# Feed-forward weights scaled ahead of an attention loop instead of being reloaded inside it

**Profiler page.** One profiled execution on the slowest core, in us unless ns is written; L12 is line 12 of the kernel. 1 busy time (PEld: TensorE's weight loads), 2 busy tenths in 40 slices (PEclk: granted clock), 3 DMA queues, 4 the chain that ended last, 5 costly groups with the idle time before them and its releaser, 6 DMA issues.

```text
span 242.9 us, 5536 instructions
## 1 busy us (share of the span) xinstructions
PE 181.7 (75%) x2077; PEld 122.0 (50%) x2082; DVE 167.2 (69%) x332; ACT 158.7 (65%) x265; POOL 149.1 (61%) x139
## 2 busy tenths in 40 slices
PE   0509699989347799499991996981988769759984
PEld 0108245544226677367661765660756535536663
DVE  3996298988967878267890585665786635778542
ACT  6435859794137588458992597594498968735860
POOL 8653039899836688458893566598289780754100
PEclk9986979999755579858998597696797979968999
DMA  7999905389999479995899699736040000011113
GB/s 146 330 393 294 217 20 166 104 164 182 257 191 144 126 188 231 189 169 140 203 192 241 190 188 179 139 93 134 0 96 5 1 3 0 0 43 46 63 66 130
DMA packets 33773, 34.41 MB, mean 142 GB/s; under 512 B 6460, under 2 KB 30164, under 8 KB 33620
## 3 DMA queue, kind: packets, MB, share of 16 engines
q1 hardware_dynamic: 33424, 33.85, 61.1%
q10 hardware_dynamic: 324, 0.22, 0.4%
HBM read 21.08 MB, written 8.39 MB: 121 GB/s over the span
## 4 chain that ended last, share of the span: by engine, by line
PE 29%; DVE 17%; ACT 14%; SPq 11%; POOL 11%; DMA 9%; issue 7%; ACTq 0%; POOLq 0%; DVEq 0%
DMA qk<-q_scr 6%; POOL rot_or_w L474 5%; PE ps L1266 5%; PE ps L1220 5%; PE ps L1349 4%; PE ps L1337 4%; SPq L327 3%; PE ps L1243 3%; ACT ctx_or_p L666 3%; DVE prod_or_out L884 3%; PE ps L1164 3%; POOL prod_or_out L512 3%; SPq L340 2%; DVE hl_or_h L899 2%; DMA qk<-mrow 2%
## 5 line engine op out<-in xcount | busy, mean ns | idle before, releaser
L914 DVE TENSOR_REDUCE nmax<-ps 128x8 f32<-128x512 f32 x64 | 42.7, 687 | 22.4 <-PE ps L1164 21.5
L666 ACT ACTIVATE ctx_or_p<-ps 128x512 f32<-128x512 f32 x64 | 37.4, 585 | 31.5 <-PE ps L1220 31.5
L512 POOL TENSOR_TENSOR proj_or_probs<-ctx_or_p,proj_or_probs 128x512 f16<-128x512 f32 x32 | 37.1, 1170 | 32.0 <-ACT proj_or_probs L679 31.9
L1220 PE MATMUL ps<-qk,k_st 97*64 97x192 f16 (+2 forms) x416 | 31.3, 274 | 16.1 <-DMA qk<-q_scr 11.7
L512 POOL TENSOR_TENSOR prod_or_out<-ctx_or_p,prod_or_out 128x512 f16<-128x512 f32 x32 | 37.2, 1171 | 8.5 <-ACT prod_or_out L679 8.2
L1164 PE MATMUL ps<-qk,q_st 96*64 96x192 f16 (+2 forms) x416 | 31.7, 276 | 10.6 <-DVE nmax L914 10.6
L474 POOL TENSOR_TENSOR rot_or_w<-prod_or_out 128x512 f32<-128x512 f32 x16 | 23.0, 1456 | 13.3 <-DVE prod_or_out L884 12.9
L1164 PEld LDWEIGHTS ps<-qk,q_st 96*64 96x64 f16 x416 | 20.1, 134 | 18.9 <-DVE nmax L914 9.9
L1220 PEld LDWEIGHTS ps<-qk,k_st 97*64 97x64 f16 x416 | 18.0, 128 | 22.5 <-DMA qk<-q_scr 12.7
L726 ACT ACTIVATE trig_or_ffn<-ps,b1u,sc 128x512 bf16<-128x512 f32 x32 | 23.3, 778 | 7.8 <-PE ps L1337 7.7
L1266 PE MATMUL ps<-wo,o_buf 128*128 128x256 f32 x64 | 23.3, 498 | 2.0 <-ACT o_buf L687 2.0
(11 more groups left out here) (120 smaller groups left out, 349.5 us busy)
## 6 DMA issues: line engine op xcount, KB each, us to landing
k_scr<-hl_or_h SPq DMA_DIRECT2D x12, 256.0 KB, 2.9
k_st<-k_scr SPq DMA_DIRECT2D x16, 176.0 KB, 3.8
qk<-q_scr SPq DMA_DIRECT2D x32, 88.0 KB, 4.1
xln_or_v<-v_all SPq DMA_DIRECT2D x16, 144.0 KB, 3.5
qk<-in_w SPq DMA_DIRECT2D x4, 512.0 KB, 10.2
trig_or_ffn<-in_w SPq DMA_DIRECT2D x8, 256.0 KB, 6.3
out_y<-prod_or_out SPq DMA_DIRECT2D x8, 256.0 KB, 2.1
x_sb<-in_x SPq DMA_DIRECT2D x1, 1536.0 KB, 9.3
```

The source lines that it names most:

```text
L512: nc.gpsimd.tensor_tensor(p_lo[ph % 2][:, cols], p32[:, g, :], p_hi[ph % 2][:, cols], ALU.subtract).then_inc(plo_ok, 1)
L666: nc.scalar.activation(p32[:, g, :], ps[:, 2 + g % 2, :], ACT.Exp, scale=SM_SCALE).then_inc(exp_ok, 1)
L914: V.tensor_reduce(nmax[:, ph % 2, HG * g:HG * g + HG], ps[:, g % 2, :].rearrange("p (h k) -> p h k", k=SEQ), AX.X, ALU.max, negate=True).t ...
L1220: ins = T.matmul(ps[64 * s:64 * s + 64, 2 + g % 2, cols], k_st[b][0:KROWS + 1, tr, c:c + SEQ], qk[0:KROWS + 1, b, 0, heads, c:c + SEQ], st ...
```

**Old kernel.**

| what | value |
|---|---|
| median of three runs | 242.83 us (242.69 to 243.86) |
| the profiled execution's own time, its span | 244.84 us, 242.9 us |
| busy: TensorE, VectorE, ScalarE, GpSimd | 181.7, 167.2, 158.7, 149.1 us |
| moved by DMA | 34.41 MB |
| second loads of the weights (`trig_or_ffn<-in_w`) | 8 of 256 KB, 6.3 us each to landing |
| DMA share from 66 to 149 us (five stretches) | 0.83 to 0.96 |
| TensorE busy in these stretches of 15 to 18 us | 10.95 to 14.71 us |
| ScalarE: one clear (128x2048 float32), one copy of 128x1024 to float16 | 1.90 us, 1.05 us |
| ScalarE: one copy of 128x512 to float16 | 0.63 us |
| idle of TensorE before the logits for `qk<-q_scr` | 11.7 us, of it 11.4 us between 66 and 165 us |

**Computes.**

```python
def weight_scale(W):
    return max(abs(W)) / 7
x = x + xattn(layernorm(x), ctx, pos)          # q, k with rotary positions, softmax, Wout, bout
z = layernorm(x)
xq  = clip(round(z / s1), -8, 7) * s1
W1q = clip(round(W1 / sw1), -8, 7) * sw1       # sw1 = weight_scale(W1): one number, needs all of W1
h   = xq @ W1q.T + b1q                         # 1024 wide
hq  = clip(round(relu(h) / s2), 0, 15) * s2
x = x + hq @ W2q.T + b2q
```

**Modification.** The raw weights are put into `qk[:, 1, 0]` instead of `qk[:, 1, 1]`; ScalarE scales them from there into the place of the rotary tables once those are used up, ahead of the loop, and then clears `qk[:, 1, 0]`. The second load of the weights is gone. `qk[:, 1, 1]` is cleared by one transfer in place of four partial ones. Both copies of the queries are loaded together. GpSimd's memsets are put in another order, with a wait for VectorE's constants (`consts_ok` 4) ahead of some. The second layer norm's variances come in three parts (8, 4 and 4 tiles) instead of two of 8, and its buffers `xq`, `xq16` are doubled; the constant row goes to another PSUM bank.

```diff
-    raw = qk[:, 1, 1, :, :]...
+    raw = qk[:, 1, 0, :, :]...
+    spare = qk[:, 0, 1, :, :].rearrange("p h t -> p (h t)")
+    xq = [... for b in (hl_or_h, spare)]
+    xq16 = [... for b in (hl_or_h, spare)]
-    PARTS2 = ((0, TILES // 2), (TILES // 2, TILES))
+    PARTS2 = ((0, 2 * WT), (2 * WT, 3 * WT), (3 * WT, TILES))
...
             zero_around(0)
-            zero_around(1)
+            sp.dma_start(qk[0:KROWS, 1, 1, :, :]..., qk[0:KROWS, 0, 1, :, :]...).then_inc(ld_zero, 16)
...
             def loads(it):
                 chunk, p = 2 * it, 4 * it
                 if it:
                     max_row(it, 0)
-                    load_main_q(chunk, 0, 1)
                     load_v(p, 0)
                     ...
                     load_main_k(chunk + 1, 1)
-                    load_main_q(chunk + 1, 1, 0)
+                    load_main_q(chunk + 1, 1)
                     extras(p + 1)
                 max_row(it, 2)
-                if it:
-                    load_main_q(chunk + 1, 1, 1)
                 load_v(p + 2, 1)
                 ...
                     load_main_k(chunk + 2, 0)
-                    load_main_q(chunk + 2, 0, 0)
+                    load_main_q(chunk + 2, 0)
                 extras(p + 3)
...
             max_row(0, 0)
-            for copy in range(2):
-                load_main_q(1, 1, copy)
...
             max_row(0, 1)
-            sp.wait_ge(prod_half, 4 * NWIDE)
+            sp.wait_ge(zeros_ok, 4)
+            load_main_q(1, 1)
             extras(1)
...
             pads(0)
-            pads(1)
-            pool.memset(xln_or_v[:, WT * DIM:], 0.0).then_inc(v_clear, 1)
             pool.wait_ge(consts_ok, 2)
             rstd1(0, 0, WT)
+            pool.wait_ge(consts_ok, 4)
+            pool.memset(xln_or_v[:, WT * DIM:], 0.0).then_inc(v_clear, 1)
             for i in range(2):
                 pool.memset(v_all[:, :, i, :, HD], 1.0 - i).then_inc(v_ones, 1)
+            pads(1)
             rstd1(1, WT, TILES)
...
             (ScalarE, last block of the front, n = 3; before, the clears of qk[:, 1, 1] stood in n = 0 and 1)
                 else:
+                    act.wait_ge(isw_ok, 1)
+                    act.wait_ge(rows_ok, 2)
+                    act.wait_ge(prod_half, 4 * NWIDE - 4)
+                    weight_scaled(0, 0)
+                    weight_scaled(1, 0)
+                    act.wait_ge(prod_half, 4 * NWIDE)
+                    weight_scaled(0, 1)
                     max_copy(0, 0)
-                if n < 2:
-                    act.wait_ge(wm_ok[n], 1)
-                    clear_maxima(1, n)
                 high_part(n, 0)
...
+            weight_scaled(1, 1)
+            for i in range(2):
+                act.wait_ge(ws_ok[i], 2)
+                clear(1, 0, i)
...
             (VectorE, tail)
             constant_row()
+            variance(3, *PARTS2[1], TILES + PARTS2[1][1], var2_ok)
             ...
             clip_hidden(0, (2, 4))
+            norm2_factors(1)
+            norm2(2)
+            clip_hidden(0, (6,))
             residual(last, 3)
             moments(last, 3)
-            clip_hidden(0, (6,))
-            variance(3, *PARTS2[1], 2 * TILES, var2_ok)
+            variance(4, *PARTS2[2], 2 * TILES, var2_ok)
```

More of the change, by code:

```diff
@@ L138, in _build @@
     rnd = sb("rnd", [P, 1])
-    raw = qk[:, 1, 1, :, :].rearrange("p h t -> p (h t)").bitcast(f32).rearrange("p (i h n) -> p i h n", i=2, h=2)
+    raw = qk[:, 1, 0, :, :].rearrange("p h t -> p (h t)").bitcast(f32).rearrange("p (i h n) -> p i h n", i=2, h=2)
     hq = [b.bitcast(bf16).rearrange("p (f t) -> p f t", f=FT) for b in (w1f, w2f)]
-    xq = hl_or_h[:, 0:2 * WT * DIM].bitcast(f32).rearrange("p (n d) -> p n d", n=WT)
-    xq16 = hl_or_h[:, 2048:3072].bitcast(bf16).rearrange("p (n d) -> p n d", n=WT)
+    spare = qk[:, 0, 1, :, :].rearrange("p h t -> p (h t)")
+    xq = [b[:, 0:2 * WT * DIM].bitcast(f32).rearrange("p (n d) -> p n d", n=WT) for b in (hl_or_h, spare)]
+    xq16 = [b[:, 2048:3072].bitcast(bf16).rearrange("p (n d) -> p n d", n=WT) for b in (hl_or_h, spare)]
     xqT = [b.bitcast(bf16).rearrange("p (k t) -> p k t", k=KD) for b in
@@ L200, in _build @@
     ld_raw = [[sem(f"ld_raw{i}_{half}") for half in range(2)] for i in (1, 2)]
-    ld_w = [[sem(f"ld_w{i}_{q}") for q in range(4)] for i in (1, 2)]
     wm_ps, wma_ok, isw_ok, c12_ok, b2_ok = (sem(n) for n in ("wm_ps", "wma_ok", "isw_ok", "c12_ok", "b2_ok"))
@@ L218, in _build @@
     TAIL = TILES // 4
-    ZEROED = 16 * 8
+    ZEROED = 16 * 5
     TABLE_BANKS = (0, 1, 2, 3)
-    PARTS2 = ((0, TILES // 2), (TILES // 2, TILES))
+    PARTS2 = ((0, 2 * WT), (2 * WT, 3 * WT), (3 * WT, TILES))
     H_BANKS, Y_BANK = 3, 4
@@ L275, in _ @@
             zero_around(0)
-            zero_around(1)
+            sp.dma_start(qk[0:KROWS, 1, 1, :, :].rearrange("r h t -> r (h t)"),
+                         qk[0:KROWS, 0, 1, :, :].rearrange("r h t -> r (h t)")).then_inc(ld_zero, 16)
             def store_keys(n, c):
@@ L322, in load_main_k, with load_main_q @@
                                  chunk_of(1, chunk)[:, cols]).then_inc(ld_main[b], 16)
-            def load_main_q(chunk, b, copy):
+            def load_main_q(chunk, b):
                 for row, heads, cols in shares():
-                    r = row + 2 * HD * copy
-                    sp.dma_start(qk[r:r + 2 * HD, b, 0, heads, :].rearrange("r h t -> r (h t)"),
-                                 chunk_of(0, chunk)[:, cols]).then_inc(ld_main[b], 16)
+                    for r in (row, row + 2 * HD):
+                        sp.dma_start(qk[r:r + 2 * HD, b, 0, heads, :].rearrange("r h t -> r (h t)"),
+                                     chunk_of(0, chunk)[:, cols]).then_inc(ld_main[b], 16)
             def load_v(tile0, b):
@@ L340, in max_row @@
                 sp.dma_start(max_row_of(j), mrow[:, j % 2, :]).then_inc(m_row[j % 2], 16)
[L342 to L349, removed]
             def extras(p):
-                if p in (1, 2):
-                    store_keys(2, p - 1)
-                if p == 3:
+                if p == 1:
+                    store_keys(2, 0)
+                    store_keys(2, 1)
+                if p == 2:
                     store_queries(2)
-                if p in (6, 7):
-                    store_keys(3, p - 6)
-                if p == 8:
+                if p in (5, 6):
+                    store_keys(3, p - 5)
+                if p == 7:
                     store_queries(3)
[L361 to L364, removed]
             def loads(it):
@@ L376, in loads @@
                         load_max_k(chunk + 2, 0)
-                    extras(p)
                     max_row(it, 1)
@@ L407, in _ @@
             load_main_k(0, 0)
-            for copy in range(2):
-                load_main_q(0, 0, copy)
+            load_main_q(0, 0)
             store_scratch(1)
-            sp.wait_ge(zeros_ok, 4)
             load_max_k(1, 1)
@@ L546, in _ @@
                 add_bias(*lagged(TAIL - 1, j, 2))
-                if j == 1:
+                if j == 0:
                     rstd2(0)
@@ L551, in _ @@
             add_bias(TAIL - 1, 3)
+            rstd2(1)
             low_part(TAIL - 1, 3)
@@ L554, in _ @@
             add_constant(0)
-            rstd2(1)
-            for n in range(1, NWIDE):
+            add_constant(1)
+            rstd2(2)
+            for n in range(2, NWIDE):
                 add_constant(n)
@@ L566, in _, with clear @@
             act.wait_ge(zero_ok, 1)
-            def clear_maxima(b, i):
-                part = qk[:, b, 1, i * HEADS // 2:(i + 1) * HEADS // 2, :].rearrange("p h t -> p (h t)").bitcast(f32)
+            def clear(b, a, i):
+                part = qk[:, b, a, i * HEADS // 2:(i + 1) * HEADS // 2, :].rearrange("p h t -> p (h t)").bitcast(f32)
                 nc.scalar.activation(part, zero[:, 0:1].to_broadcast([P, HEADS * CHUNK // 4]), ACT.Copy
@@ L573, in _ @@
             for i in range(2):
-                clear_maxima(0, i)
+                clear(0, 1, i)
             act.wait_ge(trig_arg, 1)
@@ L613, in max_copy, with weight_scaled @@
                 nc.scalar.activation(mrow[:, ph % 2, :], ps[0:HEADS, 7, DIM:DIM + P], ACT.Copy).then_inc(m_sb, 1)
+            def weight_scaled(i, half):
+                cols = slice(half * 2 * WIDE, (half + 1) * 2 * WIDE)
+                nc.scalar.activation((w1f, w2f)[i][:, cols], raw[:, i, half, :], ACT.Identity, scale=ISW[:, i:i + 1],
+                                     bias=rnd[:, 0:1]).then_inc(ws_ok[i], 1)
             norm1(0)
@@ L653, in first_normalised @@
                     act.wait_ge(rs_ok, 1)
-                if tile == WT:
-                    act.wait_ge(xqb_ok, 1)
-                nc.scalar.activation(xq[:, tile % WT, :], x_sb[:, tile, :], ACT.Identity, scale=rs[:, tile:tile + 1],
+                nc.scalar.activation(xq[tile // WT][:, tile % WT, :], x_sb[:, tile, :], ACT.Identity, scale=rs[:, tile:tile + 1],
```

(46 more changed lines are left out.)

**Predicted.** VectorE's arithmetic was taken to bound the front, DMA the attention loop, and TensorE was to stay fed in the tail. 242.8 - 3.5 - 7 - 2 = 230.3, so 230.5 us, range 223 to 238.5.

**Outcome.** Change in run time: -10.9%.

With the change the kernel takes 217.5 us (median of four runs, 216.87 to 221.34) where the kernel before takes 243.35 us in the same comparison: a ratio of 0.891, 95% interval 0.885 to 0.897, or 25.9 us less by the medians. The forecast was 230.5 us, with a range from 223 to 238.5. Some executions of one kernel come out some per cent slower at a lower granted clock, as the profiled one of after did (221.34 us at 0.867, beside 216.87 us at 0.905), so its stages are, if anything, a little longer than those of the median run, and the ratios are taken without such executions.

What follows compares the result with a forecast made beforehand.

Steps and rivals of the forecast that it cites:

- Front: Before the attention loop: memsets wait for consts_ok 4, three small VectorE operations shorten, first normalisation about 4 us earlier; 3.5 us gained.
- Loop: Attention loop: query copies issued together early and eight 256 KB weight loads dropped; 7 of TensorE's 11.4 us waits gained.
- Loop, ScalarE's scalings: Attention loop: ScalarE loses eight scalings, about 5 us at 0.63 us each; TensorE takes over soon, no separate gain counted.
- Loop, the statistics' order: Attention loop: the prediction does not mention the second layer norm's earlier variance and GpSimd power there, and gives no size.
- Tail: Feed-forward tail: own variance for tiles 8 to 11 and a second buffer move the third block's chain ahead; 2 us gained.
- The way to slower: Ahead of the loop: scalings and clears, some 8 us, delay first exponentials 5 us, loop keeps pace; about 246 us; slower 0.04.

**Why the prediction was right in direction and wrong in size.**

The forecast was 230.5 us (223 to 238.5); the measured time was 217.5 us, faster as forecast but below the range. The main cause of the 25.9 us is a set of separate stalls taken out one behind the other in time: GpSimd's memsets in the front (putting them back in their old order alone cost 8.1 us by the medians, 5.6 us between the two profiles), the weight reloads' traffic (5.0 us), one GpSimd power in the loop's last third (5.4 us), the tail's late statistics (4.6 us) and ScalarE's scalings (2.9 us). Putting all of them back gave 247.95 us, the kernel before being at 241.62 us in that comparison, so together they carry the whole gain; most of what it is slower by is a wait of 6.1 us for a reload that this kernel issues too late. The forecast failed because it gave no term to two of these stalls, the power and the scalings, and took the tail's at less than half, while of the loop it priced only TensorE's waits for the query copies.

- *Front, 3.5 us expected.* The mechanism was right. Three small VectorE operations were held about 4.6 us beside GpSimd's memsets; moved ahead of them, the product for nmr took 0.16 us and the first normalisation started at 10.77 instead of 15.86 us. By the Trainium skill, page "SBUF — State Buffer", section "Who interferes with whom", a VectorE cast can take the port pair that it shares with GpSimd, and one of the two engines then waits out the other's whole instruction. The trace agrees for the cast: 4.69 us beside the memsets, here through both of them, and 0.23 us without. The net gain at the loop's start was 4.7 us, and the order alone was worth 6.5 us there: the new scalings and clears took 1.8 us back, as they stood directly before the first exponential.
- *Loop, 7 us counted out of TensorE's 11.4 us of waits for the query copies, because these are issued earlier and the reloads are dropped.* This step had the mechanism wrong. The copies' place was worth 0.4 us by the medians (2.1 us by the ratios to the kernel before): issued behind the maximum row again, with all else changed, the kernel took 217.92 us. The eight 256 KB loads alone, put back with the copies early, cost 5.0 us (222.48 us), and with the copies late as well TensorE waited 9.5 us for them by name and the kernel took 222.88 us, 5.4 us more. So the two together come near the 7 us, but by luck: the forecast took the place in the queue for the cost and gave the traffic no term of its own. What TensorE's logits waited for behind the traffic was also the 8 KB row of maxima. It lands only 1.1 to 1.5 us ahead of the copies in the three long waits before the change, and 5.2 us after its issue, in place of 3.1 us, with the loads alone put back.
- *Loop, ScalarE's scalings.* The forecast named them, about 5 us of work, but held that TensorE takes over soon and gave them no term. Put back without transfers they were 6.4 us of work, 0.80 us each where the forecast took the 0.63 us of a copy, and cost 2.9 us; they stand between two tiles' exponentials in ScalarE's order.
- *Loop, the statistics' order: put at nothing, without a reason.* This is the step whose lack weighs most: the forecast has 7 us for the loop, which gained 14.4 us. The diff moves a power of 128x8 numbers one tile earlier on GpSimd, `if j == 1` to `if j == 0`, and ends the variance a step sooner. Before, VectorE stood 4.27 us for it, and with it the maxima, the matmuls and the exponentials behind; in the trace the kernel gained 5.2 us between tiles 12 and 13, and putting the old order back alone cost 5.4 us. The wait stands in the trace of before (VectorE for GpSimd's power, 4.3 us, once), just behind the stretch from 66 to 165 us that the forecast read.
- *Tail, 2 us expected.* The mechanism was right and this term of the sum too small: 5.4 us in the traces, 4.6 us with the statistics put back in two parts alone. TensorE's idle time before the third block's transposes was 3.55 us, and that was not all: the granted clock was 1.00 ahead of it and 0.50 for 5 us behind it. From the last low half to just behind those transposes TensorE was busy 17.94 us at a granted clock of 0.80 before and 15.63 us at 0.94 after, for about the same matmuls. The sum "TensorE is mostly busy there" left out that the busy time itself shrinks.
- *The way to slower.* ScalarE's work ahead of the loop was to delay the first exponentials by 5 us. It delays them by about 2 us: with the other parts put back, tile 0 started at 77.13 against 75.04 us.

**What to carry to other kernels.**

Price every moved line of a diff on its own, against the waits of the engine that it leaves: a single wait of 4.3 us, once, in an in-order engine that three others follow, was worth 5.4 us. The eleven microseconds of TensorE's waits for the copies were worth 0.4 us by the place in the queue that they named, and about 5 us by the traffic. A wait's releaser tells what came last, not what the wait would cost without it; if the releaser is one of several late things, moving it forward only renames the wait, so look when the others land: here the row of maxima came 1.1 to 1.5 us ahead of the copies. And a stall of TensorE can cost more than its length: behind 3.55 us of idle time the granted clock was 0.50 and four matmuls took 1.91 us that take 1.03 us without the stall. So read the clock behind a stall beside its length.

**What was not expected of the hardware.**

GpSimd's two memsets of v_all's constant columns (128x512 float16, one element in nine written) took 4.58 us together in the kernel before, about 2.3 us each, while a memset of 128x1408 float32 in one piece took 1.27 us in one place of the changed kernel and 1.61 us in another: with 0.36 of the elements it took 1.4 to 1.8 times as long. Some small VectorE operations are longer while GpSimd works: in the changed kernel the same 128x4 product for rs took 0.71 us at 193.08 us, beside GpSimd's additions, and 0.22 us at 185.26 us, when GpSimd was idle. Not all are: a copy of 128x33 took 0.20 us at 148.49 us, in the middle of GpSimd's low halves.
